# Four moves in the order of work of a graph and expert-layer kernel: constants, early weights, early scatters, one wait

## The diff under test

SyncE sends the 15 loads of constants when the gathers of groups 0 and 1 have landed, not before. On TensorE and DVE, group g of the first 12 is worked after the keys of two more tiles (KEYS_AHEAD), and group 12 after the sum of the keys is copied. ACT issues the experts' first two weight loads at the start of the last round, not after it. sent_group puts the scatters of d = 0, 1, 2 two groups sooner in POOL's list. DVE's wait for the mixed rows, at the end of mix_out, is now in the next group of edges, ahead of the add to acc.

```diff
--- before.py
+++ after.py
@@ -38,6 +38,8 @@
 
 KB = P // HD
 CONSTS = 15
+CONSTS_BEHIND = 2
+KEYS_AHEAD = 2
 LAST_ROWS = 64
 AHEAD = 5
 SCALES_AHEAD = 4
@@ -71,7 +73,7 @@
 
 def sent_group(d):
     r = DISPATCH[d][1]
-    return EARLY + BLK * 5 + 1 + LEAD if r is None else KG + RB * (r + 3) + 1 + 4
+    return EARLY + BLK * 5 + 1 + LEAD if r is None else KG + RB * (r + 3) + 1 + 2
 
 
 TOTAL = 2 * LG * X
@@ -377,6 +379,8 @@
                 sp.wait_ge(y0_kept, t + 1)
                 sp.wait_ge(y1_kept, t + 1)
                 sp.dma_start(y_v[t * P:t * P + rows_kept], ys[0:rows_kept, j, :, :]).then_inc(y_stored[j], 16)
+            for s in range(CONSTS_BEHIND):
+                sp.wait_ge(gathered[s], 16 * GT)
             sp.dma_start(vecs[:, :, :], a["vecs"][:, 0:4, :]).then_inc(const_loaded, 16)
             for dst, name in ((ones, "ones"), (blockmask, "blockmask"), (wqT, "wqT"), (b1T, "b1T"), (w1T, "w1T"), (w2T, "w2T"),
                               (wg, "wg"), (bg, "bg"), (eb1T, "eb1T"), (capcol, "capcol"),
@@ -686,8 +690,17 @@
             query(0)
             act.wait_ge(bias_ready, 1)
             act.wait_ge(const_loaded, 16 * CONSTS)
+            e_reg = act.alloc_register("act_expert")
+
+            def early_weights(v):
+                act.load(e_reg, visite[0:1, v:v + 1])
+                load_weights(act.snap(e_reg, min_val=0, max_val=X - 1), v % 2)
             for i in range(ROUNDS + 2):
                 stage = [i - r if r is not None else None for _, r in DISPATCH]
+                if i == ROUNDS + 1:
+                    act.wait_ge(plan_ready, 1)
+                    early_weights(0)
+                    early_weights(1)
                 for d in range(LAST_D):
                     if stage[d] == 1:
                         scale_rows(d)
@@ -713,14 +726,6 @@
                     if stage[d] == 1:
                         turned(d, 1)
                         turned(d, 2)
-            e_reg = act.alloc_register("act_expert")
-
-            def early_weights(v):
-                act.load(e_reg, visite[0:1, v:v + 1])
-                load_weights(act.snap(e_reg, min_val=0, max_val=X - 1), v % 2)
-            act.wait_ge(plan_ready, 1)
-            early_weights(0)
-            early_weights(1)
             act.activation(table_use[:, :], eps[:, :], ACT.Gelu)
 
 
@@ -957,8 +962,8 @@
             for t in range(NT):
                 if t + 1 < NT:
                     keys(t + 1)
-                if t % 2 == 0:
-                    group(t // 2)
+                if t >= KEYS_AHEAD and t % 2 == 0:
+                    group((t - KEYS_AHEAD) // 2)
                 if t == 0:
                     pe.wait_ge(mask_kept, 1)
                 summed(t)
@@ -973,6 +978,7 @@
                     last = pe.transpose(turn_bank[:, (k * CC + c) * P:(k * CC + c + 1) * P],
                                         gs[:, k, c * P:(c + 1) * P], ident[:, :])
             last.then_inc(g_turned, 1)
+            group(KG - 1)
             pe.wait_ge(b2c_ready, 1)
             for m in range(CC):
                 for c in range(CC):
@@ -1198,7 +1204,7 @@
                 row = acc[:, bass.ds(t, 1), :]
                 dve.tensor_tensor(row, row, banks[:, bass.ds((p + 1) % 2, 1), 0:C], ALU.add).then_inc(pair_added, 1)
 
-            def edges(q, stored=0):
+            def edges(q, stored=0, mixed=0):
                 if q % BLK == 0:
                     dve.load(bounds, ranges[0:1, 2 * (NG - BLK - q):2 * (NG - q)])
                 dve.wait_ge(gathered[q % SL], 16 * GT * (q // SL + 1))
@@ -1218,6 +1224,9 @@
                                           ALU.is_equal, ALU.mult).then_inc(onehot_ready, 1)
                     if stored:
                         dve.wait_ge(out_stored, 16 * stored)
+                        alone(dve)
+                    if mixed:
+                        dve.wait_ge(mix_done, mixed)
                         alone(dve)
                     add_pair(p)
                     dve.reg_mov(before_tile, d)
@@ -1328,7 +1337,6 @@
                     row = acc[:, t + k, :]
                     dve.scalar_tensor_tensor(row, u2[:, k, :], rs2[:, k:k + 1], row, ALU.mult, ALU.add)\
                        .then_inc(mix_done, 1)
-                dve.wait_ge(mix_done, tiles_mixed(i))
 
             ch_w = Chain(dve, dve_w)
 
@@ -1468,8 +1476,8 @@
             ch_p.link(dve.memset(before[:, LG, :], 0.0))
             ch_p.link(dve.memset(rows[:, :, :, C:ROW], 0.0))
             for t in range(NT):
-                if t % 2 == 0:
-                    edges(t // 2)
+                if t >= KEYS_AHEAD and t % 2 == 0:
+                    edges((t - KEYS_AHEAD) // 2)
                 if t + 1 < NT:
                     keys(t + 1)
             dve.wait_ge(const_loaded, 16 * CONSTS)
@@ -1478,6 +1486,7 @@
             for c in range(CC):
                 last = dve.tensor_copy(gs[:, c, :], g_banks[c][:, 0:C + 1])
             last.then_inc(gs_ready, 1)
+            edges(KG - 1)
             dve.wait_ge(b2_made, 1)
             dve.tensor_tensor(b1e, b1T[:, :], b2_bank[:, 0:CC], ALU.subtract).then_inc(bias_ready, 1)
             edges(KG)
@@ -1520,7 +1529,7 @@
                 if i >= 2:
                     mix_out(i - 2)
                 if i + 1 < ROUNDS + 2:
-                    edges(KG + RB * (i + 1))
+                    edges(KG + RB * (i + 1), mixed=tiles_mixed(i - 2) if i >= 2 else 0)
                 for d, (g, _) in enumerate(DISPATCH):
                     if stage[d] == 2:
                         chosen[d] = choose_early(d, g)
@@ -1562,6 +1571,7 @@
                 result(ch_m, e, n % 2, n % 2, 0)
 
             ch_m = Chain(dve, dve_m)
+            dve.wait_ge(mix_done, NT)
             dve.wait_ge(plan_ready, 1)
             turned(0, 0)
             meta_kept(0, 0, 0)
```

## The computation

```python
# x [3125, 256]; 50000 edges (src, dst, type, weight), sorted by dst
xn = _layernorm(x)
x = x + _L0_gnn_ref(xn, weight, src, dst, edge_type_8, edge_weight) + _L0_mix_ref(xn[None], ...)[0]
x = x + _L0_ffn_ref(_layernorm(x)[None], Wg, bg, W1, b1, W2, b2)[0]

def _L0_gnn_ref(...):            # per edge: h[src] * w, summed by (type, dst),
    agg = segment_sum(msg, seg)  # then a block-diagonal matmul per type (8 types)
    return einsum('rnbi,rbio->nbo', agg, W)

def _L0_mix_ref(...):            # linear attention (elu+1 keys and queries, 8 heads),
    x1 = layer_norm(t + x)       # layernorm, two dense layers with gelu, layernorm
    return layer_norm(gelu(x1 @ W1.T + b1) @ W2.T + b2 + x1)

def _L0_ffn_ref(...):            # top-2 of 8 experts per row, hidden width 1024
    out = out + w_dense[:, e:e + 1] * (gelu(xf @ W1[e] + b1[e]) @ W2[e] + b2[e])
```

## The kernel as it stood

| | |
|---|---|
| runs | 1071.4, 1068.11, 1070.8 us |
| profiled execution | 1067.29 us, span 1065.5 us |
| busy: PE, DVE, ACT, POOL | 880.8, 523.9, 322.4, 557.4 us |
| chain that ended last, by engine | PE 61%, DVE 18%, issue 7%, DMA 5%, DVEq 3%, POOL 2% |
| 0 to 98 us, messages | PE busy 71.15 us, DMA share 0.84 |
| 98 to 112 us | PE busy 2.79 us, DMA share 0.85 |
| 112 to 200 us, keys and 13 groups | PE busy 80.95 us |
| 480 to 520 us, from the rounds to the experts | PE busy 22.27 us, granted clock 0.76 |
| indirect scatter to expert_rows, issue to landing | median 2.5 us |

### Profiler output for the unedited kernel

One profiled execution on the slowest core, in us unless ns is written; L12 is line 12 of the kernel. 1 busy time (PEld: TensorE's weight loads), 2 busy tenths in 40 slices (PEclk: granted clock), 3 DMA queues, 4 the chain that ended last, 5 costly groups with the idle time before them and its releaser, 6 DMA issues.

```text
span 1065.5 us, 19234 instructions
## 1 busy us (share of the span) xinstructions
PE 880.8 (83%) x5024; PEld 754.5 (71%) x5025; DVE 523.9 (49%) x1878; ACT 322.4 (30%) x744; POOL 557.4 (52%) x585
## 2 busy tenths in 40 slices
PE   4885799897788676864999999999619999999995
PEld 2443677676667565753888888888519989899994
DVE  4663344587778786874545444344312222222221
ACT  2443122143335233330222222222204333333432
POOL 4453777577555177577777777776141121212211
PEclk9999899999899898887899999999759999999998
DMA  8889433233322133237466666675331452524221
GB/s 293 348 336 324 139 106 106 82 105 104 104 70 75 41 110 119 68 106 264 138 190 184 199 188 207 220 218 180 114 107 31 114 168 60 165 62 114 35 40 21
DMA packets 57435, 150.58 MB, mean 141 GB/s; under 512 B 11463, under 2 KB 34519, under 8 KB 49368
## 3 DMA queue, kind: packets, MB, share of 16 engines
q0 software_dynamic: 29072, 65.35, 23.4%
q1 hardware_dynamic: 22336, 44.64, 11.7%
q10 hardware_dynamic: 5960, 39.80, 10.0%
HBM read 105.60 MB, written 44.15 MB: 141 GB/s over the span
## 4 chain that ended last, share of the span: by engine, by line
PE 61%; DVE 18%; issue 7%; DMA 5%; DVEq 3%; POOL 2%; ACTq 2%; ACT 2%; SPq 1%; POOLq 0%
PE banks L1052 17%; PE banks L1044 16%; PE banks L849 14%; PE banks L811 4%; DVE oh L1217 3%; PE banks L872 2%; DVE scratch L1303 2%; DVE scratch L1277 2%; PE banks L801 1%; DMA ln2b<-in_vecs 1%; PE banks L1031 1%; DVE acc L1199 1%; DMA ys<-expert_rows 1%; PE banks L865 1%; DVE scratch L1312 1%
## 5 line engine op out<-in xcount | busy, mean ns | idle before, releaser
L517 POOL DMA_INDIRECT ys<-rel_messages,idx x392 | 378.0, 964 | 154.1 <-issue 125.7
L849 PE MATMUL banks<-ys,oh 128*128 128x256 f32 x976 | 248.3, 404 | 61.4 <-DVE oh L1217 60.3
L734 ACT ACTIVATE ys<-banks,eb1T 128x128 f32<-128x128 f32 x432 | 155.2, 367 | 360.4 <-PE banks L1044 335.6
L849 PEld LDWEIGHTS banks<-ys,oh 128*128 128x128 f32 x976 | 188.2, 201 | 104.5 <-issue 80.2
L1217 DVE TENSOR_SCALAR oh<-iota,dstf,ew 128x128 f32 x488 | 143.5, 361 | 88.7 <-issue 36.8
L565 POOL DMA_INDIRECT out<-scratch,toki x34 | 52.6, 1548 | 210.0 <-DVEq L1666 195.6
L1044 PE MATMUL banks<-ys,xnT 128*128 128x128 f32 x896 | 111.0, 283 | 7.7 <-ACT ys L734 6.3
L1044 PEld LDWEIGHTS banks<-ys,xnT 128*128 128x128 f32 x896 | 108.1, 198 | 10.8 <-ACT ys L734 7.7
L1044 PE MATMUL banks<-ys,xn 128*128 128x128 f32 x832 | 100.0, 277 | 6.3 <-ACT ys L734 6.3
L1044 PEld LDWEIGHTS banks<-ys,xn 128*128 128x128 f32 x832 | 96.9, 192 | 8.7 <-ACT ys L734 7.8
L1052 PE MATMUL banks<-xnT,ys 128*128 128x256 f32 x448 | 101.3, 379 | 0.0
(11 more groups left out here) (202 smaller groups left out, 920.9 us busy)
## 6 DMA issues: line engine op xcount, KB each, us to landing
rel_messages<-ys SPq DMA_DIRECT2D x24, 1024.0 KB, 4.5
xnT<-in_ew ACTq DMA_DIRECT2D x18, 1024.0 KB, 6.6
xn<-in_ew ACTq DMA_DIRECT2D x18, 1024.0 KB, 7.0
ys<-expert_rows SPq DMA_DIRECT2D x56, 132.0 KB, 3.0
ys<-rel_messages,idx POOLq DMA_INDIRECT x392
out<-acc SPq DMA_DIRECT2D x5, 640.0 KB, 3.8
acc<-in_x SPq DMA_DIRECT2D x1, 1280.0 KB, 15.3
expert_rows<-padrows SPq DMA_DIRECT2D x9, 132.0 KB, 1.7
```

The source lines that it names most:

```text
L517: pool.indirect_dma_start(out=ring[:, q % SL, j, :], out_offset=None, in_=y_dram[:, :], in_offset=bass.IndirectOffsetOnAxis(ap=idx[:, c:c ...
L734: act.activation(h[:, m, :], up_banks[m % UB][:, m // UB * P:m // UB * P + P], ACT.Gelu, bias=eb1T[:, bass.ds(e, 1), m:m + 1].rearrange("p ...
L849: mm = pe.matmul(banks[:, bass.ds(p % 2, 1), 0:C], oh[:, k % 2, j, :], ring[:, slot, j, :] if isinstance(slot, int) else ring[:, bass.ds(s ...
```

## Expected

Limits in turn: a DMA wait at the first group, the TensorE-VectorE chain in the rounds, POOL's list before the experts. Sum -8 - 2 + 8 + 9 - 2 - 4 = +1, plus about 2: 1074 us, 8 in 10 between 1063 and 1083.

## On the chip

The kernel now needs 0.64% more time.

The changed kernel took 1075.47 us (median of 5 runs, 1074.15 to 1079.44) beside 1068.11 us for the kernel before (median of 5 runs, three of them those of the first table, whose median alone is 1070.8): ratio 1.0064, 95% interval 1.0038 to 1.009. It is slower by 0.64%, clear of the noise. The profiled execution has a span of 1073.4 us where it was 1065.5.

What follows compares the result with a forecast made beforehand.

Steps and rivals of the forecast that it cites:

- start: Before the rounds: first group's last gather lands sooner and keys of two more tiles fill TensorE's gap; 8 us off.
- moved wait: In the rounds: the wait for mixed rows moves behind the one-hots; 2 us off over all rounds.
- two stalls of 9 and 8 us: VectorE waits for group 41 at d = 0 (9 us) and group 50 at d = 1 (8 us).
- 2 caught up: Of VectorE's two stalls in the rounds, some 2 us are caught up by the other engines.
- 4 absorbed: The 11.69 us of idle time before the experts' first tile absorbs about 4 us of the delay.
- 2 more in the experts' steps: Experts' steps, whose gathers start later: about 2 us more.
- The mechanism that decides the sign: At d = 0 and d = 1 POOL already waits for slots; nearer scatters start no sooner and delay two groups' gathers.
- the third scatter: At d = 2 an undelayed scatter gains POOL's 4 us lateness, but VectorE then waits for groups 56 and 57.
- the 2.5 us of the estimate: Landing time of the first group's last gather without constants in the queues, against 7.04 us with them.
- The early weights: Before the experts' first tile: VectorE's wait for groups 56 and 57 eats what earlier weights could give.
- The strongest way to the faster side: VectorE's slack and idle time before the first tile absorb nearly all of both stalls: 1063 us; chance of faster 0.26.

## Review

### Why the prediction was right

**The measured outcome and its cause.** The kernel became 0.64% slower because the three early scatters were put two groups sooner in POOL's list. With that one number put back and the rest of the change kept, it took 1051.33 us, 1.7% less than before; with that number alone changed in the kernel before, it took 1093.25 us. So the scatters cost 23 to 24 us, and the rest of the change wins about 19 us.

**The forecast total owes much to luck.** The prediction had the kernel at 1074 us, 1.5 us from the measured time. Its terms give 10 us won (start and moved wait) and 13 us lost (two stalls of 9 and 8 us, 2 caught up, 4 absorbed, 2 more in the experts' steps). The runs show 19 us won and 23 to 24 us lost. The mechanism that decides the sign was right; two errors of about 9 and 10 us cancel. The larger parts of them are the moved wait (2 us forecast, 7 to 9 us measured) and the third scatter, which has no cost of its own in the sum and costs 5.9 us when it alone is nearer.

**Why nearer was not sooner.** The prediction said that POOL, which runs its list in order, already stood waiting for the slots of the first two scatters (27.95 and 9.12 us before), so that a scatter placed sooner could not start sooner and would only put its ten DMAs in front of the gathers of two groups. That held: POOL's waits grew to 39.63 and 17.18 us, and the slots, not the place in the list, set the start. For the third scatter it said that POOL was 4 us late for the slots and that a nearer one would gain that: the slots were made at 475.7 us and the scatter started at 479.90 us before; it starts at 476.63 us now, 3.3 us sooner.

**The waits of VectorE.** It forecast 9 and 8 us of waiting in rounds 9 and 12 (the first is 10 by its own figures, 389 less 379 us). The trace has 10.76 and 8.81 us, and by the events behind them 10.5 and 8.1 us were lost. About 1 us was caught up by other engines, where 2 us had been allowed.

The forecast that indirect DMAs from one engine queue up behind each other rests on durations: each holds POOL for 0.95 to 1.0 us and 0.30 us more pass before the next, so the gathers behind a scatter of ten start 12.8 to 13.5 us after its first DMA, and a group of four takes 5 us. The Trainium skill, in "DMA: Bandwidth & Descriptors", section "SWDGE vs HWDGE vs iDMA", says that for DMAs issued from GpSimd a core of that engine computes the descriptors in software. The trace agrees in so far as POOL is busy for 0.95 to 1.0 us of the 1.25 to 1.3 us that each issue takes.

**The start.** It forecast 8 us from the constants loaded later and the keys done in the gap. The first group started 3.9 us sooner and the sum of the keys was copied 10.5 us sooner. With the wait still in its old place and the scatters back the kernel took 1060.4 us (four runs, 1057.2 to 1065.0), about 10 us less than before, and its last gather was issued 6.9 us sooner; both include the early weights. So 8 us can't be told from what was measured. How it splits between the constants and the order of the keys was not run apart. For the constants speaks that the last gather of the first group landed in 3.89 us, not 7.04; the 2.5 us of the estimate were not reached.

**The moved wait was mis-sized.** It was taken at 2 us over all rounds. It was worth 7 to 9 us (1060.4 us without it, 1051.33 us with it, the scatters in their old place): the idle time between the mixed rows and the next one-hots, in 12 places, fell from 9.8 to 1.0 us. This is why 14.9 us were won by round 8 where 10 had been forecast for the whole; with the wait in its old place it was 7.1 us.

**The first tile, and what comes behind it.** The prediction let the idle time before the experts' first tile absorb 4 us of the delay and charged 2 us to the steps behind it, so that the first tile would be about 1 us late. In fact the first tile was turned 1.6 us sooner than before, and then 7.5 us were lost in the experts' steps. The step that failed is that small charge: POOL's list was not followed past the first tile. From the second scatter to the last gather POOL has no pause but the 0.30 us between two DMAs and, in the changed kernel, the 2.59 us wait. In 315.2 us it now does what took 302.1 us, because two groups (10 us) that it used to gather while it waited for the slots have moved into this run, and because it waits 2.59 us in the middle. It starts the run 6.4 us sooner. 10 + 2.6 - 6.4 = 6.2 us, and its last gather is 6.8 us later, the span 7.9 us longer. The loss shows where VectorE waits 10.77 us for an add to the output that POOL issued 6.7 us later than before, behind the ten scatters of the fourth dispatch. That add took 8.3 us to land, beside two weight loads of 1 MB on the same 16 DMA engines, where the median of such adds is 3.8 us.

The Trainium skill, in "DMA: Bandwidth & Descriptors", section "Issuing engines are not separate DMA queues", says that DMAs of all engines run on the same 16 DMA engines and interleave. The 8.3 us agree with that.

**The early weights** brought nothing that can be measured beside the nearer scatters: with them back behind the rounds the changed kernel took 1074.86 us beside 1075.47. They do bring the first tile 5.8 us forward, but with them the chain that ended last runs through POOL's list up to the add at 614.05 us, and the matmuls of the early steps wait for that. Without them it runs through the matmuls from the first tile on. The two chains come out within 1 us of each other. What the early weights are worth with the scatters in their old place was not run.

**The strongest way to the faster side** was that VectorE's slack and the idle time before the first tile swallow the waits. It did not come. The two stalls of 10.76 and 8.81 us passed on nearly whole, and the first tile of the changed kernel is turned 21.8 us later than with the scatters in their old place. The idle time does take up part of the wait that the third scatter makes, but POOL's lateness passes it by: with only the third scatter nearer the first tile came 3.9 us later and the kernel took 1057.26 us beside 1051.33, about the 6.10 us for which POOL stood.

### What to carry to other kernels

When an engine issues DMAs from one list in order, ask of an item moved forward whether the engine stands there waiting already. If it does, the item starts no sooner, and everything it has overtaken starts later by its whole length, which was about 13 us for ten DMAs here. Then follow that engine's list to the point where it next has a pause: work that used to fill a wait costs its full time once it is moved into a stretch without pauses, however much slack another engine shows in between. And a semaphore wait belongs as late as its first real user: here, moved behind the one-hots, it gave 7 to 9 us for no work saved.

### What the runs showed that was not expected

The time from POOL's last gather to the end of the kernel hardly changes: 324.9 to 331.7 us in eight kernels whose last gather lies between 721 and 766 us. TensorE is busy for 82% of the span and POOL for 52%, and yet where the last gather falls tells the time of the kernel, since neither the 0.30 us between two DMAs nor an in-order wait is in a busy share. That does not make POOL the limit everywhere: in the kernel before, and in the changed one with the late weights, the chain that ended last has no step of POOL between 515 and 700 us.

The four kernels that have both the early weights and the moved wait met one long wait for an add to the output, at the result of the eighth tile; the add stands in POOL's list behind the ten scatters of the fourth dispatch: 10.77 us in the changed kernel, 11.03 us with the scatters back, 10.68 us with only the first scatter nearer, 10.96 us with only the third.

The granted clock of TensorE over the whole span goes with the time: 0.941 before, 0.938 in the changed kernel, 0.948 with the scatters back, 0.928 with only the scatters nearer. How much of the differences is clock and how much is waiting was not told apart.
